# A transposing load of activations: two pieces of 512 rows at a group's start, or eight of 128 rows beside its pairs

### What is the reference?

```python
x = _layernorm(x + _L0_attn_ref(x, W_qkv, b_qkv, W_out, b_out))   # y1
gate = jnp.einsum('bsd,hd->bsh', x, wg)     # D = 1024, HIDDEN = 3072
up   = jnp.einsum('bsd,hd->bsh', x, wu)
h    = silu(gate) * up
out  = _layernorm(x + jnp.einsum('bsh,dh->bsd', h, wd))
```

### What was edited?

The load of the next group is issued as eight transposing DMAs of 128 rows, one ahead of the h store of each of the pairs 0 to 7, on a semaphore of its own (`s_fmt`); group 0 is still loaded in halves. On GpSimd the sums of y1 move from pairs 4 to 8 to pairs 9, 10 and 11 (two, two and one), and the sums of the down weights from pairs 9 and 10 to 5 and 6.

```diff
@@ GpSimd, in the loop over pairs
-                        elif 4 <= p <= 8:
-                            if p == 4:
+                        elif p == 5 or p == 6:
+                            for k in range(3) if p == 5 else range(3, 5):
+                                wd_sum(grp, k)
+                        elif p >= 9:
+                            if p == 9:
                                 g.wait_ge(s_m7, NP * grp)
-                                g.wait_ge(s_fm, 32 * (grp + 2))
-                            y_sum(p - 4, grp + 1)
-                        elif p == 9 or p == 10:
-                            for k in range(3) if p == 9 else range(3, 5):
-                                wd_sum(grp, k)
+                                g.wait_ge(s_fmt, 128 * (grp + 1))
+                            for k in ((0, 1), (2, 3), (4,))[p - 9]:
+                                y_sum(k, grp + 1)
@@ the sync engine's queue
+            def yraw_tile(g, k):
+
+                rows = slice(1024 * g + 128 * k, 1024 * g + 128 * k + 128)
+                q.dma_start_transpose(sets[g % 2][0][:, k // 4, :, 128 * (k % 4):128 * (k % 4) + 128],
+                                      y1b_h.ap()[rows, :]).then_inc(s_fmt, 16)
...
                         q.wait_ge(s_m7, NP * g)
-                    for half in range(2):
-                        yraw_load(g + 1, half)
...
                 for p in range(NP):
+                    if p < 8 and g + 1 < NG:
+                        yraw_tile(g + 1, p)
                     h_store(NP * g + p)
@@ TensorE
-                t.wait_ge(s_fm, 32 * (g + 1))
+                if g == 0:
+                    t.wait_ge(s_fm, 32)
+                else:
+                    t.wait_ge(s_fmt, 128 * g)
```

More of the change, by code:

```diff
@@ L157, in build_program @@
     s_fm, s_st = sem("y1fm_in"), many("out_st", 4)
+    s_fmt = sem("y1fm_tile_in")
     s_hw, s_hr = many("h_out", 2), many("h_in", 4)
```

### What does the profiler show before the change?

The page is one execution under the profiler, slowest core; times in us unless marked ns, Lnnn a source line. Parts: engine busy times, 40 slices in busy tenths (PEclk is TensorE's granted clock), DMA queues, the critical chain, the costliest instruction groups (busy, mean ns, idle before and its releaser), DMA issues.

```text
span 2719.1 us, 41746 instructions; the slowest of 8 cores (2577.6 to 2719.1 us)
## 1 busy us (share of the span) xinstructions
PE 2424.2 (89%) x13952; PEld 1116.7 (41%) x13952; DVE 1547.7 (57%) x1990; ACT 809.0 (30%) x1002; POOL 1359.1 (50%) x1029
## 2 busy tenths in 40 slices
PE   6999999999599398598895995968999899999998
PEld 2454544454244143243342442423444344444443
DVE  1467777766376266275563763645666555555554
ACT  0344444444333133132231331322333111221121
POOL 1266766665243042152341431512354788888885
PEclk9999999999899699799897997988999899999999
DMA  9588887877957968969669598595576555555552
GB/s 164 132 226 214 214 220 216 241 215 225 175 178 179 117 196 157 145 190 187 165 197 142 196 164 157 198 148 159 196 244 182 216 192 193 213 216 191 193 213 93
DMA packets 213937, 507.12 MB, mean 187 GB/s; under 512 B 78688, under 2 KB 135008, under 8 KB 194016
## 3 DMA queue, kind: packets, MB, share of 16 engines
q1 hardware_dynamic: 149568, 219.74, 33.9%
q10 hardware_dynamic: 46080, 226.51, 26.8%
q0 software_dynamic: 18080, 58.20, 11.4%
HBM read 367.56 MB, written 156.24 MB: 193 GB/s over the span
## 4 chain that ended last, share of the span: by engine, by line
PE 76%; SPq 13%; DMA 5%; DVE 3%; issue 2%; POOL 1%; ACT 1%; ACTq 0%; DVEq 0%; POOLq 0%
PE unit L723 34%; PE unit L786 21%; SPq L487 13%; PE unit L610 8%; PE unit L680 7%; PE unit L623 4%; DMA h_scr<-hst 3%; PE unit L667 1%; DMA wqkv_bf<-wqkv 1%; PE unit L598 1%; PE unit L647 1%; DVE y L914 0%; DVE bst L919 0%; DVE cc L964 0%; DVE ca L978 0%
## 5 line engine op out<-in xcount | busy, mean ns | idle before, releaser
L723 PE MATMUL unit<-y_sums_b,wb 128*128 128x512 bf16 x2304 | 530.0, 387 | 196.2 <-DVE cc L964 141.8
L405 POOL TENSOR_TENSOR ca<-ca,cb 128x1024 f32<-128x1024 f32 x96 | 225.0, 2344 | 949.6 <-ACT cb L1143 949.5
L786 PE MATMUL unit<-wds,h_sums 128*128 128x512 bf16 x1920 | 429.4, 382 | 11.7 <-DVE h_sums L998 8.8
L723 PEld LDWEIGHTS unit<-y_sums_b,wb 128*128 128x128 bf16 x2304 | 228.1, 99 | 480.4 <-issue 218.5
L723 PE MATMUL unit<-y_sums_a,wa 128*128 128x512 bf16 x1536 | 370.7, 385 | 39.1 <-DMA wa<-wa_scr 36.1
L964 DVE TENSOR_TENSOR cc<-unit,ca 128x1024 f32<-128x1024 f32 x96 | 117.6, 1225 | 484.5 <-POOL ca L405 250.4
L723 PE MATMUL unit<-yraw,wa 128*128 128x512 bf16 x1536 | 366.1, 381 | 5.2 <-DVE y L914 5.2
L439 POOL TENSOR_TENSOR h_sums<-ht 128x1536 bf16<-128x1536 bf16 x96 | 299.4, 3120 | 58.4 <-PE unit L786 45.1
L786 PEld LDWEIGHTS unit<-wds,h_sums 128*128 128x128 bf16 x1920 | 188.8, 98 | 241.9 <-issue 18.4
L723 PEld LDWEIGHTS unit<-y_sums_a,wa 128*128 128x128 bf16 x1536 | 151.9, 99 | 229.3 <-issue 55.0
L1125 ACT ACTIVATE sg<-unit 128x512 bf16<-128x512 f32 x192 | 114.6, 597 | 392.4 <-PE unit L723 392.4
(11 more groups left out here) (87 smaller groups left out, 3031.7 us busy)
## 6 DMA issues: line engine op xcount, KB each, us to landing
wa<-wa_scr ACTq DMA_DIRECT2D x96, 1024.0 KB, 6.1
wb<-wb_scr ACTq DMA_DIRECT2D x96, 768.0 KB, 4.8
h_scr<-hst SPq DMA_DIRECT2D x96, 512.0 KB, 3.7
ht<-h_scr SPq DMA_DIRECT2D x32, 1536.0 KB, 7.3
xr<-x SPq DMA_DIRECT2D x64, 512.0 KB, 7.5
y_scr<-y ACTq DMA_DIRECT2D x64, 512.0 KB, 7.2
xrd<-y_scr SPq DMA_DIRECT2D x64, 512.0 KB, 8.6
out<-y1p SPq DMA_DIRECT2D x64, 512.0 KB, 4.4
```

The source lines that it names most:

```text
L405: g.tensor_tensor(ca[:, i % 2, :], ca[:, i % 2, :], cb[:, :], ALU.subtract).then_inc(s_t, 1)
L723: mm = t.matmul(bank[:, 512 * gu:512 * (gu + 1)], w[:, 128 * dc:128 * (dc + 1)], y_of(m, i // NP)[:, dc, :], start=begin and dc == 0, stop ...
L786: mm = t.matmul(bank[:, 512 * (q % 2):512 * (q % 2) + 512], a, wds[p][:, WD[m]], start=begin and p == 0, stop=p == NP - 1, skip_group_chec ...
```

### How fast was the old version?

| | us |
|---|---|
| median of 3 runs (lowest, highest) | 2715.01 (2677.93, 2827.58) |
| the profiled execution | 2720.72 |
| its span, slowest core (all: 2577.6 to 2719.1) | 2719.1 |
| PE busy | 2424.2 (89%) |
| DVE busy | 1547.7 (57%) |
| POOL busy | 1359.1 (50%) |
| chain that ended last: PE | 76% |
| chain that ended last: sync queue (SPq), line 487 | 13% |

### Did it help?

Faster: a run takes 8.2% less time than it did.

The changed kernel takes 2478.53 us (median of 4 runs, 2473.27 to 2692.55); the kernel before, run four times by then, 2760.9 us (2677.93 to 2827.58). In some runs one die is granted a lower clock than the other; the ratios here leave those runs out, so they need not equal the quotient of the two medians. The ratio is 0.9185, with a 95% interval of 0.903 to 0.9341.

The account below looks back on a forecast made before the run. It took TensorE's stops at group starts, behind the held sync queue, as the removable cost: 2715 - 249 = 2466 us, with 28 us coming back for late weight loads, forecast 2495 us, range 2450 to 2590.

Parts of the forecast that it names:

- The price of a group's start: Gate and up stage: each of seven group boundaries costs about 35.6 us of TensorE stop, 249 us in all.
- the sync queue held by the load: Group starts: transposing halves hold the sync queue 57.5 us, h stores are late, h buffers stay full, VectorE then TensorE stop.
- A piece takes 7.2 us: Sync queue, eight pairs per group: a quarter-half piece takes 57.5 / 8 = 7.2 us, hidden within a pair's 12 us.
- 28 us come back: Eight pairs per group: DMA is full, some weight loads come late; 4 us a group, 28 us in all.
- The 56 us of transposing work per group: DMA engines, bad stretch: of 71 us of work, about 56 is transposing, to be spread over eight pairs.
- the place of the sums: GpSimd: two sums and the subtraction take 10.5 us, fit in a pair, and end before the next group's products need them.
- The way to slower: Eight pairs per group: a 128-row piece costs about 25 us, kernel about 3190 us; chance of slower 0.06.

### Why was the prediction right?

The forecast was 2495 us, 2450 to 2590; measured were 2478.53 us, a ratio of 0.9185.

**The main cause.** A transposing load of 1024 rows queued at once, in the same stretch as the weight loads, is in most groups stretched several times over; while it lasts it holds the sync queue, so that h stores are late, and it makes the weight loads late as well. The old code with its weight loads left out from pair 2 on shows it: the two halves at the group's start held the queue for 13 us (9.53 to 13.81 us over all cores) instead of 57.5 (10.98 to 67.75), TensorE no longer waited at the group's starts, and the kernel took 2470.6 us, ratio to before 0.9076. Pieces of 128 rows, one per pair, come to the same time with the weight loads kept: 1.9 us of the queue each, groups of 145.04 us instead of 180.1. That they stay short because little is in flight at any time fits the runs but is not shown: the first group has the same pieces at the same distance, and there they were stretched too.

**The price of a group's start, about 35.6 us, seven of them 249 us: right.** The forecast took the distance of two group starts (180.1 us) less twelve pairs without a stop (144.5 us). Groups without a stop take about 145 us (860.09 to 1005.13: 145.04), 35.1 us less than before, in every group after the first.

**That it is the sync queue held by the load: half the story.** The forecast told the stop as a chain from stuck h stores to full buffers of h to VectorE. With the pieces issued together at the group's start the kernel took 2624.04 us; with the h stores moved to ScalarE's queue besides, 2586.96 us, and the larger part of what TensorE still waited for was weight loads (40.1 us, against 24.0 us for VectorE). In the kernel before, too, 90.5 us of its waits on the slowest core were for weights and 141.8 us for VectorE; on the core with the span of 2717.3 us it was 155.2 us for weights and 74.3 us for VectorE. Of the ways tried with the weight loads kept, only small and spread pieces together remove both: halves of 512 rows spread over the group left 2574.4 us, pieces of 128 rows not spread left 2624.04 us.

**A piece takes 7.2 us, in proportion to 57.5: too much by a factor of four.** After the first group it holds the queue for 1.9 us. The 57.5 us was a stretched length and not the load's own; 13 us without weight loads is nearer, and 13 / 8 = 1.6 us. A length read beside other traffic was scaled as if it were a property of the load. The error cost nothing, since after the first group the pieces stay well below the 12 us that a pair gives them; but that the pieces would not be stretched as the halves were was assumed and not argued, and in the first group it did not hold. In that respect the number came out right by luck.

**28 us come back, because the DMA is full in eight pairs of each group: too much.** The 56 us of transposing work per group had been read from a stretch beside the load, where the DMA share was 1.27 (71 us less two pairs' 6.9 us each is 57). A share above 1 is more time than the engines have, so part of it is packets that overlap or wait, and not work. Over a later group with pieces the share was 0.72 to 0.73 on the slowest core, against 0.57 in a stretch of the kernel before without a transposing load: by that, an estimate, the pieces add (0.725 - 0.57) x 145 = 22 us a group. TensorE had no gap. Only the first group gave something back: 156.29 - 145.04 = 11.3 us, with pieces of up to 15.8 us. That is 17 us less than the 28 put down, which is what the forecast was too high by (2495 - 2478.53 = 16.5 us); the runs of the kernel before lie too far apart (2677.93 to 2827.58 us) to make more of the agreement. Why the first group of the changed kernel has long pieces, and no later one, is open: on the slowest core it issued about the same loads as a later group.

**On the place of the sums the forecast held.** Two sums of 4.1 us and the subtraction fit into a pair, and the sums waited for nothing, before as after. Moving them alone brought nothing that the runs show (the fastest took 2734.39 us, beside 2710.23 us for the fastest of before).

**The way to slower, a piece as long as a half (about 25 us)**, did not come about; the longest single piece, in a first group, held the queue for 19.02 us. A run in which each piece went out together with a weight load took 2470.61 us, the piece landing in 8.1 instead of 5.2 us.

The Trainium skill, "DMA: Bandwidth & Descriptors", section "Queues, rings and completion order", says that each DMA engine takes turns between the queues that have work for it, packet by packet. That fits with both loads being late when both have much queued; the runs show the lateness, not the turns.

**Left open.** In the run without weight loads all eight cores went without them. Whether a load is stretched by its own core's weight loads, in the engines, or by all cores' together, in memory, was not told apart. Nor was the size between 128 and 512 rows at which the stretch sets in; the long single pieces of the first group say that size is not all.

### What carries over to other kernels?

A long transposing load costs more than its own time when other loads run beside it: cut it into pieces and spread them over the stretch before they are needed; small pieces issued together, or large ones spread, gave 3% and 5% here where both gave 8%. Before scaling a DMA's duration from a trace, ask what ran beside it, and look for the shortest instance of it: on the core with the span of 2577.6 us one of the old loads took 12.27 us while another took 41.75 us. When one DMA is moved ahead of waiting stores, look at the loads of other queues too, not only at the queue that is held.

### What did the runs show of the hardware that was not expected?

The transposing load and the weight loads delay each other far more than their bytes would let one expect. The landing of a half, median of 14 on the slowest core between 690 and 1860 us, in the kernel before and then without the weight loads:

```profile
yraw<-y1b_scr SPq DMA_TRANSPOSE x14, 42.3
```

```profile
yraw<-y1b_scr SPq DMA_TRANSPOSE x14, 9.8
```

That is a factor of 4.3 between the slowest cores; over all cores the medians were 19.3 to 42.3 us and 7.8 to 9.8 us. Yet weight loads and h stores alone kept the DMA busy for only 0.57 of a stretch without a transposing load, and moved 195 GB/s there; beside a transposing load it moved 119 GB/s. The weight loads suffer as much. On core 1 of the kernel before, issues from 1600 to 1660 us, beside a load, and then from 1680 to 1780 us:

```profile
wa<-wa_scr ACTq DMA_DIRECT2D x3, 1024.0 KB, 35.1
```

```profile
wa<-wa_scr ACTq DMA_DIRECT2D x8, 1024.0 KB, 4.9
```

A spread piece, issued 0.14 us ahead of a 1024 KB weight load, costs that load only 0.3 us (6.5 to 6.8 us), so being in flight together is not enough for the stretch. But one piece per pair does not always prevent it. Issues of the changed kernel from 703 to 860 us, slowest core, its first group:

```profile
wa<-wa_scr ACTq DMA_DIRECT2D x11, 1024.0 KB, 14.7
...
yraw<-y1b_scr SPq DMA_TRANSPOSE x8, 22.7
```

From 860 to 1650 us the same loads landed in 6.5 and 5.2 us. What sets the stretch off is not shown.
